# Mask matmuls of 64 columns in place of 128 in a causal attention with a mixture of experts

## The edit

The left operand keeps its two halves: half f holds the identity's rows for queries 64f to 64f+62, with zeros in the other columns. The right operand is now one matrix of 64 rows and 64 columns for both matmuls, and matmul f writes the key columns 64f to 64f+63 alone. Rows 0 to 62 of the right operand are the triangle; row 63 is -1e30 throughout, and the left operand's row 63 is zero for f = 0 and one on queries 0 to 63 for f = 1, which masks the right keys for the left queries. Identity row 63, whose triangle row is zero, gives way to it. The operands are put together in the prologue by 10 DMAs instead of 8, with one more small tile set up by GpSimd.

```diff
--- before.py
+++ after.py
@@ -220,7 +220,8 @@
     ident_b = sb("ident_b", [P, P], BF16)
     causal = sb("causal", [P, P], BF16)
     mask_l = sb("mask_l", [P, 2, P], BF16)
-    mask_r = sb("mask_r", [P, 2, P], BF16)
+    mask_r = sb("mask_r", [P, HALF], BF16)
+    last_rows = sb("last_rows", [1, 2, P], BF16)
     ones_f = sb("ones_f", [P, P], F32)
     rope = sb("rope", [P, T], F32)
     w_qkv = sb("w_qkv", [P, 3 * C], F32)
@@ -383,13 +384,15 @@
 
         def set_fixed_rows():
 
-            sp.wait_ge(const_set, 8)
+            sp.wait_ge(const_set, 10)
             for g in range(2):
+                last = HALF * (g + 1) - 1
                 for f in range(2):
-                    sp.dma_start(mask_l[HALF * g:HALF * (g + 1), f, :], ident_b[HALF * f:HALF * (f + 1), :])\
-                      .then_inc(masks_in, 16)
-                    sp.dma_start(mask_r[HALF * g:HALF * (g + 1), f, :], causal[HALF * f:HALF * (f + 1), :])\
-                      .then_inc(masks_in, 16)
+                    sp.dma_start(mask_l[HALF * g:last, f, :], ident_b[HALF * f:HALF * (f + 1) - 1, :]).then_inc(masks_in, 16)
+
+                sp.dma_start(mask_l[last:last + 1, :, :], last_rows[:, :, :]).then_inc(masks_in, 16)
+                sp.dma_start(mask_r[HALF * g:last, :], causal[0:HALF - 1, 0:HALF]).then_inc(masks_in, 16)
+                sp.dma_start(mask_r[last:last + 1, :], causal[0:1, HALF:P]).then_inc(masks_in, 16)
 
         def fixed_rows_of(q):
 
@@ -514,12 +517,14 @@
         pool.memset(causal[:, :], 0.0).then_inc(const_set, 1)
         pool.memset(minus_half[:, :], -0.5).then_inc(const_set, 1)
         pool.memset(zero[:, :], 0.0).then_inc(const_set, 1)
-        pool.wait_ge(const_set, 4)
+        pool.memset(last_rows[:, :, :], 0.0).then_inc(const_set, 1)
+        pool.wait_ge(const_set, 5)
+        pool.memset(last_rows[:, 1, 0:HALF], 1.0).then_inc(const_set, 1)
         pool.affine_select(out=ident[:, :], in_=ident[:, :], compare_op=ALU.not_equal, fill=1.0, base=0,
                            pattern=[[-1, P]], channel_multiplier=1).then_inc(const_set, 1)
         pool.affine_select(out=causal[:, :], in_=causal[:, :], compare_op=ALU.is_ge, fill=MASKED, base=0,
                            pattern=[[-1, P]], channel_multiplier=1).then_inc(const_set, 1)
-        pool.wait_ge(const_set, 6)
+        pool.wait_ge(const_set, 8)
         pool.tensor_copy(ident_b[:, :], ident[:, :]).then_inc(const_set, 1)
         pool.memset(ones_f[:, :], 1.0).then_inc(const_set, 1)
 
@@ -725,7 +730,7 @@
 
         for c in range(T // BANK):
             act.dma_start(x_t[:, BANK * c:BANK * (c + 1)], xT[:, BANK * c:BANK * (c + 1)]).then_inc(x_first[c], 16)
-        act.wait_ge(const_set, 8)
+        act.wait_ge(const_set, 10)
         clear_stacks(act, 2)
         for c, which in CHUNKS:
             high_part_of(0, c, which, START.index(f"{'qk'[which]}{c}+"))
@@ -1040,7 +1045,7 @@
                 if diag:
 
                     for f in range(2):
-                        last = pe.matmul(out[:, w - P:w], mask_l[r:r + HALF, f, :], mask_r[r:r + HALF, f, :],
+                        last = pe.matmul(out[:, w - P + HALF * f:w - P + HALF * (f + 1)], mask_l[r:r + HALF, f, :], mask_r[r:r + HALF, :],
                                          start=False, stop=f == 1)
             last.then_inc(max_full, 1)
 
@@ -1169,11 +1174,11 @@
                         run_side(b, q, job, side_at(b, q, job))
 
         pe.wait_ge(w_qkv_in, 16)
-        pe.wait_ge(const_set, 9)
+        pe.wait_ge(const_set, 11)
         for job in START[:-1]:
             side_job(0, 0, job, START.index(job))
         pe.wait_ge(const_in, 16 * NCONST)
-        pe.wait_ge(masks_in, 16 * 8)
+        pe.wait_ge(masks_in, 16 * 10)
         for n in range(NMAX):
             fill_max(0, 0, n)
         for n in range(AHEAD):
```

## What the kernel has to compute

```python
# x: (4, 1024, 128); attention with 16 heads of 8 channels
q, k = q * f, k * f                          # f: rope factor
att = einsum('bhqd,bhkd->bhqk', q, k) / sqrt(8)
att = where(tril, att, finfo.min)            # causal mask
y = softmax(att) @ v
x = layernorm(x + y @ W_proj.T + b_proj)
# experts: 8, each 128 -> 512 -> 128 with relu; the top 2 of a router, weighted by a softmax
x = layernorm(x + moe(x))
```

## The kernel as it stood

| what | value |
|---|---|
| median of 3 runs | 833.74 us (826.94 to 835.45) |
| profiled execution, its own time | 828.14 us |
| its span | 826.3 us |
| busy PE / DVE / ACT / POOL | 701.9 / 524.8 / 450.1 / 301.6 us |
| reductions of ring_max (L759) | 370.1 us in 640 |
| mask matmuls (L1043) | 137.2 us in 1024, mean 236 ns |

### Its profile

How to read it: one execution, slowest core, us unless ns; L and a number is a source line. 1 busy time by engine, 2 the same in 40 slices (tenths; PEclk the granted TensorE clock), 3 DMA queues, 4 the chain that set the end, 5 groups by cost and what they waited for, 6 DMA issues and landing times. The chain is left out here.

```text
span 826.3 us, 17904 instructions
## 1 busy us (share of the span) xinstructions
PE 701.9 (85%) x5614; PEld 446.7 (54%) x5614; DVE 524.8 (64%) x1310; ACT 450.1 (54%) x942; POOL 301.6 (36%) x393
## 2 busy tenths in 40 slices
PE   4999999999999998999989999999611999999900
PEld 2665555555545554554545545543411999999900
DVE  5887888878988786888868869860250122222246
ACT  3026776666577664656756646678300555555415
POOL 6011232221225633123543312164262355555566
PEclk9559999999999997999989969999755999999955
DMA  3414115304304423120550411000134977777474
GB/s 107 75 26 84 53 25 71 64 18 75 92 3 76 93 41 71 39 80 9 83 103 13 72 41 52 2 29 21 45 107 126 321 245 223 225 229 227 125 179 126
DMA packets 64245, 76.40 MB, mean 92 GB/s; under 512 B 8205, under 2 KB 50959, under 8 KB 64160
## 3 DMA queue, kind: packets, MB, share of 16 engines
q1 hardware_dynamic: 54720, 63.71, 31.5%
q0 software_dynamic: 4544, 8.47, 3.3%
q10 hardware_dynamic: 4896, 3.15, 1.5%
HBM read 43.88 MB, written 14.76 MB: 71 GB/s over the span
## 5 line engine op out<-in xcount | busy, mean ns | idle before, releaser
L669 ACT ACTIVATE pt<-ring_exp 128x512 f32<-128x512 f32 (+2 forms) x640 | 321.5, 558 | 222.2 <-PE ring_exp L1059 219.7
L759 DVE TENSOR_REDUCE neg<-ring_max 128x1 f32<-128x512 f32 (+3 forms) x640 | 370.1, 631 | 74.8 <-PE ring_max L1043 55.7
L1038 PE MATMUL ring_max<-k_st,q_st 62*128 62x512 f32 (+3 forms) x768 | 276.1, 440 | 20.3 <-DVE neg L759 11.9
L1059 PE MATMUL ring_exp<-q_st,k_st 64*128 64x512 f32 (+3 forms) x768 | 250.1, 418 | 8.7 <-DMA q_st<-shift_t 4.3
L1038 PEld LDWEIGHTS ring_max<-k_st,q_st 62*128 62x128 f32 x768 | 137.1, 202 | 106.0 <-DVE neg L759 87.9
L1075 PE MATMUL o_bank<-pt,v_aug 128*32 128x512 f32 (+3 forms) x1536 | 171.8, 521 | 9.0 <-ACT o_t L677 4.3
L1059 PEld LDWEIGHTS ring_exp<-q_st,k_st 64*128 64x128 f32 x768 | 130.2, 193 | 71.1 <-ACT pt L669 44.1
L560 POOL TENSOR_SCALAR_AFFINE_SELECT pt<-pt 128x512 f32<-128x512 f32 x128 | 81.2, 636 | 213.0 <-ACT pt L669 212.8
L1043 PE MATMUL ring_max<-mask_r,mask_l 64*128 64x128 bf16 x1024 | 137.2, 236 | 0.0
L1320 POOL DMA_INDIRECT y_dram<-y_gated,dest_i x78 | 76.7, 983 | 80.7 <-DVE y_gated L1402 68.8
L1397 DVE TENSOR_TENSOR y_sum<-yp,w 128x256 f32<-128x256 f32 x39 | 16.6, 425 | 112.9 <-PE yp L1470 112.9
(11 more groups left out here) (130 smaller groups left out, 442.5 us busy)
## 6 DMA issues: line engine op xcount, KB each, us to landing
w<-in_w_all SPq DMA_DIRECT2D x39, 578.0 KB, 4.4
xin<-rows_dram SPq DMA_DIRECT2D x39, 130.0 KB, 2.6
rows<-x_dram SPq DMA_DIRECT2D x16, 256.0 KB, 3.0
q_st<-high SPq DMA_DIRECT2D x60, 64.0 KB
k_st<-high SPq DMA_DIRECT2D x60, 64.0 KB
q_st<-qk SPq DMA_DIRECT2D x60, 64.0 KB
k_st<-qk SPq DMA_DIRECT2D x60, 64.0 KB
x_res<-in_x SPq DMA_DIRECT2D x4, 512.0 KB, 4.1
```

Source lines behind the costliest of these rows:

```text
L669: act.activation(pt[:, slot, head_slice(heads), 0:w], ring_exp[(FILL0[g] + k) % RING_EXP][:, 0:len(heads) * w] .rearrange("p (h w) -> p h ...
L759: dve.tensor_reduce(neg[:, q % 2, piece, head_slice(heads), i], ring_max[n % RING_MAX][:, 0:len(heads) * w].rearrange("p (h w) -> p h w", ...
L1038: last = pe.matmul(out, q_st[rows, q, h // 2, P * i:P * (i + 1)], k_st[rows, q, h // 2, k0:k0 + w], start=True, stop=not diag)
L1059: last = pe.matmul(ring_exp[s % RING_EXP][:, place * w:(place + 1) * w], k_st[rows, q, h // 2, P * j:P * (j + 1)], q_st[rows, q, h // 2, q ...
```

## Forecast, written ahead of the run

The prediction took no single engine as the bound, with TensorE and VectorE waiting for each other in the score fills; 833.74 us less 5 to 6 us gave about 828 us, with 818 to 836 us to hold 8 times in 10.

## Measured

Change in run time: -0.83%.

The kernel after took 821.44 us (median of 20 runs, 816.3 to 829.9), the kernel before 829.52 us in the same comparison (20 runs, 822.96 to 835.45). The ratio is 0.9917, 95% interval 0.9895 to 0.9938: 6.9 us of 829.52, with 5.1 to 8.7 us as its bounds. The three first runs of the kernel before, median 833.74 us, lay 4.2 us above the median of its twenty. The two medians are 8.1 us apart, 0.9903; the document goes by the ratio of 0.9917. Some executions of a kernel take over 1.5% longer than its fastest, at a lower granted clock, and the ratios leave them out. The profiled execution took 821.21 us, with a span of 819.4 us.

What follows compares the result with a forecast made beforehand.

Steps and rivals of the forecast that it cites:

- Neither engine alone sets the pace; TensorE and VectorE wait for each other.: Attention score fills: weight loads of new fills idled 106.0 us, 87.9 ended by the reduction; reduction idled 74.8, 55.7 by masks.
- Half the columns are half the streaming, 0.027 us a matmul.: Mask matmuls in the score fills: 64 columns fewer save 0.027 us in each of 1024, 28 us of streaming.
- The upper and lower 64 rows overlap, so 14 us of elapsed time lies there.: Mask matmuls of alternating heads: the two row halves overlap, so 28 us of streaming is about 14 us elapsed.
- Four tenths of that reaches the end, 5 to 6 us.: Score fills: only where the reduction waits for TensorE, 55.7 of 143.6 us, is time saved, 5 to 6 us.
- The weight loads may keep two short matmuls from following in half the time.: Mask matmuls: the 1024 weight loads of 103 ns stay and may leave less gain; no separate size given.
- The prologue's two DMAs hide.: Prologue: one more small DMA pair hides behind loading and projecting; no time was added for it.
- A lower granted clock could make it slower.: TensorE, idle more often between fills, gets a lower clock: about 14 us lost, 842 us; slower by over 1%, chance 0.08.
- The level.: Whole kernel: the forecast of about 828 us started from a median before of 833.74 us.

## Afterwards

### Why the prediction was mostly right, and which term was off

The main cause of the gain is fewer columns streamed in the 1024 mask matmuls of the path between a max fill and its reduction. With only the columns put back to 128, everything else left as changed, the kernel stood at 0.9964 of before; with 64 columns it stood at 0.9917 (of the 3 us between 0.9964 and 1 most stay unexplained). A matched string is one stretch of TensorE's work with 12 mask matmuls, the same in each kernel, at full clock. It shortened from 1.72 to 1.60 us; where VectorE doesn't hold its first max fill, from 1.50 to 1.34 us, and with the columns put back it took 1.50 us again. The wait of the reductions for TensorE fell from 74.8 to 60.8 us; with the columns put back it was 70.2.

- *Neither engine alone sets the pace; TensorE and VectorE wait for each other.* Right. The change took its time from VectorE's wait, and left TensorE's wait for VectorE as it was (106.0 and 107.6 us). Halving the reductions' columns took about 140 us off VectorE's work (370.1 to 229.9 us) and only 26 us off the kernel with the old masks (ratio 0.9687).
- *Half the columns are half the streaming, 0.027 us a matmul.* Right at 64 columns: a pair lasts 0.23 us, 0.05 less than with 128, and its second mask starts 0.04 us after the first instead of 0.07. The Trainium skill, "TensorE: Matmul & The Clock Gate", section "Back-to-back issue gap", lets the gap between matmuls that follow each other follow the columns at 128 and puts a floor of about 25 ns under 1 to 64 columns. The traces agree on the floor and not on its size: the second of a pair starts 0.04 us after the first with 64 columns and with 8 alike (string 1.60 and 1.56 us). Each of these matmuls has a weight load of its own.
- *The upper and lower 64 rows overlap, so 14 us of elapsed time lies there.* Right, or a little too much: 10 to 13 ns a matmul in the strings, 10 to 14 us over 1024.
- *Four tenths of that reaches the end, 5 to 6 us.* This is the term that was mis-sized. 6.9 us came off by the ratio (5.1 to 8.7), of 10 to 14 us: 0.5 to 0.7, where the lower bound of 5.1 us would still allow four tenths. The runs that took more away speak against it. With the masks left out altogether, 29.8 us came off of 49 that the string's price gives, 0.6; with one mask matmul in place of two, 16.1 of 19 us; with 8 columns, 14.9 of 14 us. How much is really held back stays open: the profiled execution after ran at a mean clock of 0.884 against 0.892, and at one clock the two would lie about 12 us apart (an estimate from the spread of executions, about 6 us for 0.01), nearly all that the strings give. The prediction's four tenths set the reduction's wait for TensorE, 55.7 us, against the wait of weight loads for VectorE, 87.9 us. But a waiting weight load isn't an idle array: exp fills and value products run meanwhile, and the fills' own matmuls idled only 11.9 us for VectorE. With 11.9 in place of 87.9 the quotient is 55.7 of 67.6, or 0.8. This reason is read from the page of the profile, and no run tested it.
- *The weight loads may keep two short matmuls from following in half the time.* Hardly at 64 columns, where the second starts 0.04 us after the first and half of the old step would be 0.035; but 64 columns is where it ends, as 8 columns give the same 0.04 us. And a matmul has a price that narrowing doesn't touch: the string took 1.56 us with masks of 8 columns and 1.15 us with no masks, so 34 ns of the 47 that a mask of 128 columns costs (1.72 less 1.15 us, over 12) are not columns. Where the string's first max fill isn't late it is 36 of 51 ns. With one mask matmul of 128 columns in place of two (half of the queries left unmasked), the kernel took 818.92 us, ratio 0.9806, for the same columns as the change's 0.9917. Which part of it is the issue and which the weight load, no run separates. The Trainium skill, "TensorE: Matmul & The Clock Gate", section "The mechanism" of the part on packing small matmuls, says that a weight load overlaps running matmuls only when it is for other rows of the array; both masks of a pair, and the fill before them, use the same 64 rows. By that rule the load of the second mask would wait for the first mask's matmul. The trace before doesn't show it so: the two loads of a pair, 0.097 us each, span 0.12 us together from 272.92 us on, so that the second runs from about 272.94 to 273.03 us, inside the modelled time of the first mask's matmul in the same rows (from 272.92 us, 0.23 us long).

```profile
272.92 0.12 PEld L1043 LDWEIGHTS ring_max<-mask_r,mask_l 64*128 64x128 bf16 x2
```

- *The prologue's two DMAs hide.* Right: the first max fill starts at 22.2 us in place of 21.7, but with the same ten DMAs and the columns put back it started at 21.6 us, so the 0.5 us isn't theirs.
- *A lower granted clock could make it slower.* The kernel didn't get slower, and the 100 us named had 0.91 before and 0.93 after. But the clock of the whole profiled execution was lower after the change, 0.884 against 0.892. One pair doesn't tell whether the change does this: the twenty executions after ran at 0.872 to 0.897 (mean 0.888), and seventeen of the kernel before, in a later comparison, at 0.880 to 0.897 (mean 0.889).
- *The level.* 828 us was worked out from a median of 833.74 us over three runs. Over twenty it is 829.52 us. Of the 6.6 us between 828 and 821.44, 4.2 us are this, which has nothing to do with the change; the other 2.4 us is what came off beyond the forecast, 8.1 us by the medians.

### What to carry to other kernels

Price small matmuls in a matched string of work and not by their own length: 236 ns a piece read as 47 ns in the string, of which only 10 to 13 ns went with the half of the columns. Look for a wait at the start of such a string, and compare only strings that hold the same one. Where a small matmul can be had wider and once instead of narrow and twice, take that first: half as many of the same total columns came out about 9 us faster here (0.9806 against 0.9917, from two comparisons; that kernel leaves half of the queries unmasked and shows the price alone). When a gain is under 1%, set the mean granted clocks of the executions beside their times. When two engines wait for each other, one's wait over the sum of both is a rough share at best, and a wait of the weight loads alone is no idle time of the array.

### What the runs showed of the hardware

- A bf16 mask matmul of 64 rows costs 47, 37 and 34 ns of elapsed time at 128, 64 and 8 columns in one matched string and 51, 38 and 36 ns in another: going from 64 to 8 columns gives 2 to 3 ns, from 128 to 64 gives 10 to 13.
- Two mask matmuls in a row with different weights in the same 64 rows start 0.07 us apart with 128 columns, and 0.04 us apart with 64 and with 8.
- Executions of one and the same kernel follow their mean granted TensorE clock: the kernel before took 828.61 us at 0.895 and 838.4 us at 0.884 on the same chip. The slope over the executions of all kernels of this study, about 6 us for 0.01, is nearly the size of the change's whole gain. What sets the clock of an execution isn't known from these runs.
